# A four-layer network on one core: the last output projection joined to the last norm, the experts' results combined inside the last attention, norm statistics taken inside the feed-forwards

**Profiler page.** One profiled execution on the slowest core, in us unless ns is written; L12 is line 12 of the kernel. 1 busy time (PEld: TensorE's weight loads), 2 busy tenths in 40 slices (PEclk: granted clock), 3 DMA queues, 4 the chain that ended last, 5 costly groups with the idle time before them and its releaser, 6 DMA issues. The chain is left out here.

```text
span 4088.5 us, 66766 instructions
## 1 busy us (share of the span) xinstructions
PE 2876.8 (70%) x21419; PEld 1566.3 (38%) x21419; DVE 2340.1 (57%) x4688; ACT 1736.1 (42%) x4217; POOL 874.9 (21%) x1113
## 2 busy tenths in 40 slices
PE   3688855685557777787775577787778530968885
PEld 2344434453424444444442233333333230942221
DVE  5566577557756666666653445454445452148885
ACT  2355612221124555555552344444444301227775
POOL 3100022221134444444432100000000006022320
PEclk8788967786768899899897566676666655979998
DMA  5322120001000000000002777777777515753331
GB/s 162 57 51 54 37 82 1 1 1 46 1 9 19 19 10 19 19 10 19 19 10 84 188 187 194 193 194 192 187 196 193 132 44 166 204 113 58 66 61 38
DMA packets 467747, 340.98 MB, mean 83 GB/s; under 512 B 66466, under 2 KB 431452, under 8 KB 467428
## 3 DMA queue, kind: packets, MB, share of 16 engines
q1 hardware_dynamic: 446692, 309.01, 31.2%
q0 software_dynamic: 8928, 21.01, 1.9%
q10 hardware_dynamic: 11808, 7.08, 0.6%
HBM read 174.71 MB, written 146.81 MB: 79 GB/s over the span
## 5 line engine op out<-in xcount | busy, mean ns | idle before, releaser
L1191 DVE TENSOR_REDUCE a_soft_NM<-a_soft_s_ps 128x2 f32<-128x1024 f32 (+3 forms) x512 | 511.7, 1020 | 190.4 <-PE a_soft_s_ps L1126 120.6
L1228 ACT ACTIVATE a_soft_PTS<-a_soft_st_ps 128x512 f32<-128x512 f32 (+3 forms) x1024 | 458.1, 521 | 148.3 <-PE a_soft_st_ps L1102 102.9
L495 PE MATMUL a_soft_pt_ps<-net_ident,a_soft_PR 128*128 128x128 f32 x1280 | 328.3, 369 | 119.7 <-ACT a_soft_PTS L597 113.6
L643 ACT ACTIVATE a_soft_PR<-a_soft_s_ps,a_soft_least 128x128 f32<-128x128 f32 (+3 forms) x512 | 264.0, 527 | 340.0 <-DVE a_soft_least L618 234.6
L1097 PE MATMUL a_soft_st_ps<-a_soft_QS,a_soft_KS 50*128 50x512 bf16 (+4 forms) x1024 | 256.9, 357 | 61.9 <-ACT a_soft_PTS L1228 33.8
L495 PEld LDWEIGHTS a_soft_pt_ps<-net_ident,a_soft_PR 128*128 128x128 f32 x1280 | 182.8, 180 | 217.5 <-ACT a_soft_PR L643 157.1
L2377 PE MATMUL f_run_ps<-f_WQKV,f_run_HT 128*128 128x512 f32 x384 | 229.4, 688 | 19.1 <-POOL f_run_HT L2501 10.6
L1139 PE MATMUL a_soft_o_ps<-a_soft_PTS,a_soft_VR 128*32 128x512 f32 (+3 forms) x2048 | 239.7, 542 | 0.1
L2508 POOL TENSOR_TENSOR f_run_QK<-f_run_QK,w_RAW 128x512 f32<-128x512 f32 x128 | 163.3, 1276 | 351.4 <-DVE w_RAW L2563 349.2
L2701 ACT ACTIVATE f_run_PB<-f_run_ps,f_run_MX 128x128 f32<-128x128 f32 x512 | 180.3, 378 | 135.7 <-DVE f_run_MX L2585 135.7
L618 DVE CUSTOM_DVE_ANT_0 a_soft_s_ps<-a_soft_s_ps,a_soft_BIAS 128x128 f32<-128x128 f32 (+1 forms) x256 | 92.9, 363 | 205.4 <-PE a_soft_s_ps L540 170.9
(11 more groups left out here) (394 smaller groups left out, 6300.6 us busy)
## 6 DMA issues: line engine op xcount, KB each, us to landing
a_soft_BIAS<-skew_d SPq DMA_DIRECT2D x256, 191.0 KB, 4.2
band_d<-a_soft_PR SPq DMA_DIRECT2D x256, 191.0 KB, 3.7
skew_d<-a_soft_RS SPq DMA_DIRECT2D x128, 256.0 KB, 4.4
a_soft_PB<-band_d SPq DMA_DIRECT2D x128, 256.0 KB, 3.1
f_run_W<-in_L_ffn_w SPq DMA_DIRECT2D x72, 256.0 KB, 2.9
query_rows_d<-a_proj_PARTS SPq DMA_DIRECT2D x96, 128.0 KB, 3.6
key_rows_d<-a_proj_PARTS SPq DMA_DIRECT2D x96, 128.0 KB, 3.8
a_soft_QS<-query_rows_d SPq DMA_DIRECT2D x32, 384.0 KB, 9.0
```

The costliest lines, as they stand in the source:

```text
L495: last = pe.transpose(pt_ps[:, slot, kb * P:(kb + 1) * P], PR[:, n % NPR, OFF + kb * P:OFF + (kb + 1) * P], ident[:])
L643: act.activation(PR[:, n % NPR, OFF:OFF + width(j)], s_ps[:, n % 4, 0:width(j)], ACT.Exp, bias=least[:, n:n + 1], scale=-1.0).then_inc(pro ...
L1191: dve.tensor_reduce(NM[:, T % 2, j, p, :], s_ps[:, ring["s", a] % 2, :, 0:width(j)], AX.X, ALU.max, negate=True).then_inc(max_ready, 1)
L1228: act.activation(PTS[:, T % 2, 2 * p + par, kb, q0:S], st_ps[:, e % 3, q0:S], ACT.Exp, scale=scale).then_inc(probs_ready, 1)
```

**Starting point.**

| | us |
|---|---|
| median of 3 runs (lowest, highest) | 4088.51 (4087.85, 4097.94) |
| the profiled execution's own time | 4090.42 |
| its span, first to last instruction | 4088.5 |
| PE busy, DVE busy, ACT busy, POOL busy in the span | 2876.8, 2340.1, 1736.1, 874.9 |
| mean granted TensorE clock (1 is 2.4 GHz) | 0.795 |

**Patch.**

- `layernorm_stage`: the X loads move from SP's queue to ACT's; loads that the stage itself doesn't need (`late`) come after the others under a semaphore that only SP waits for. The square root comes before the four turned weights are copied. Each weight is turned into its own place, without a wait of PE on ACT.
- Statistics: in n1 and n2 the loop L173 is gone; `fp4_ffn` takes the four `bn_stats` of a batch after its addition to X.
- The third output projection: `project_out` is gone. n3 (`project=`) loads the sums of all 8 batches in the compact form, inverts them in one instruction, stores them, loads them spread, and then norms, projects, adds and takes `bn_stats` batch by batch. Wo is turned there, and a2_turn turns three weights. `shift` in a2_turn is now 128 x 8, and the addition reads it with stride 0 over the heads.
- `turned_attention`: the key tile is set in two halves as float32 (half as many elements), with `init_done` after each, VR is set by POOL, and the bias addition on POOL comes at t = 0.
- `combine` is inside the last attention: one DVE instruction in each of 8 steps for batches 0 to 6, and 8 after the loop for batch 7. The stores of 4 tiles go out batch by batch.
- The angles of layer 1 leave POOL in f0 and become 18 DVE steps in the first attention (t = 10 to 78, every fourth).

```diff
@@ layernorm_stage, SP
-            for b, src in enumerate(fill):
-                sp.dma_start(X[:, TB * b:TB * (b + 1), :], src).then_inc(x_loaded[b], 16)
+            if project is not None:
+                OD = H * (HD + 1) * S
+                for b in range(B):
+                    sp.dma_start(SC[:, b, :], bass.AP(heads_d.tensor, heads_d.offset + b * OD + HD * S, [[(HD + 1) * S, H], [S // HD, HD], [1, S // HD]])
+                                 ).then_inc(sums_loaded, 16)
+                for b in range(B):
+                    sp.dma_start(O[:, b, :], bass.AP(heads_d.tensor, heads_d.offset + b * OD, [[(HD + 1) * S, H], [S, HD], [1, S]])).then_inc(o_loaded[b], 16)
             for dst, src in loads:
                 sp.dma_start(dst, src).then_inc(loaded, 16)
+            for dst, src in late:
+                sp.dma_start(dst, src).then_inc(late_loaded, 16)
+            if project is not None:
+                sp.wait_ge(inverted, 1)
+                sp.dma_start(bass.AP(inverse_d.tensor, inverse_d.offset, [[S // HD, P], [H * S, B], [1, S // HD]]), SC[:]).then_inc(r_stored, 16)
+                sp.wait_ge(r_stored, 16)
+                for b in range(B):
+                    sp.dma_start(RB[:, b, :], bass.AP(inverse_d.tensor, inverse_d.offset + b * H * S, [[S, H], [0, HD], [1, S]])).then_inc(r_loaded[b], 16)
@@ layernorm_stage, DVE
+            if project is not None:
+                dve.wait_ge(sums_loaded, 16 * B)
+                dve.reciprocal(SC[:], SC[:]).then_inc(inverted, 1)
+                for b in range(B + 1):
+                    if b < B:
+                        dve.wait_ge(o_loaded[b], 16)
+                        dve.wait_ge(r_loaded[b], 16)
+                        dve.tensor_tensor(O[:, b, :], O[:, b, :], RB[:, b, :], ALU.mult).then_inc(normed, 1)
+                    if b >= 1:
+                        dve.wait_ge(y_ready, b)
+                        xs = X[:, TB * (b - 1):TB * b, :].rearrange("p a f -> p (a f)")
+                        dve.tensor_tensor(xs, y_ps[:, (b - 1) % 2, :], xs, ALU.add).then_inc(added, 1)
+                        dve.drain()
+                        for t in range(TB * (b - 1), TB * b):
+                            dve.bn_stats(st[:, t, :], X[:, t, :])
@@ layernorm_stage, ACT
+            for b, src in enumerate(fill):
+                act.dma_start(X[:, TB * b:TB * (b + 1), :], src).then_inc(x_loaded[b], 16)
+            if stats is not None:
+                act.wait_ge(var_ready, 1)
+                act.activation(rstd[:], var[:], ACT.Sqrt).then_inc(sd_ready, 1)
             if first_act is not None:
                 first_act(act)
...
@@ turned_attention
-            dve.memset(KN[:], 1.0)
-            dve.memset(VR[:], 0.0)
-            dve.drain()
-            dve.memset(VR[:, :, :, :, HD:HD + 1], 1.0).then_inc(init_done, 1)
+            for u in range(2):
+                dve.memset(KN[:, u, :].bitcast(F32), TWO_ONES).then_inc(init_done, 1)
...
+                if angles is not None and t >= 10 and t % 4 == 2 and (t - 10) // 4 < ANGLE_STEPS:
+                    dve.drain()
+                    angle_step(dve, (t - 10) // 4, *angles)
...
+                if fetch is not None and t >= 55 and (t - 55) // 32 < B - 1 and (t - 55) % 32 < 2 * TB:
+                    b, n = (t - 55) // 32, (t - 55) % 32
+                    combine(dve, fetch, b, n // TB, n % TB)
+            if fetch is not None:
+                for n in range(2 * TB):
+                    combine(dve, fetch, B - 1, n // TB, n % TB)
...
+def angle_step(dve, n, ang, kk, th, quarter):
+    if n < 2:
+        dve.tensor_scalar(ang[:, n, :], kk[:], th[:, n:n + 1], None, ALU.mult)
+        return
+    a, n = ang[:, (n - 2) // 8, :], (n - 2) % 8
+    kk = kk[:]
+    if n == 0:
+        dve.tensor_scalar(kk, a, float(1 / (2 * np.pi)), quarter[:, 0:1], ALU.mult, ALU.add)
...
+    elif n < 6:
+        dve.scalar_tensor_tensor(a, kk, -TWO_PI[n - 3], a, ALU.mult, ALU.add)
...
@@ fp4_ffn, add(b)
                 dve.tensor_tensor(xs, y_ps[:], xs, ALU.add).then_inc(y_added, 1)
+                dve.drain()
+                for t in range(TB * b, TB * (b + 1)):
+                    dve.bn_stats(stats[:, t, :], X[:, t, :])
@@ relative_attention
-                          [(skew_base[:], cst["skew_base"]), (shift[:].rearrange("p (h d) -> p h d", d=HD), bass.AP(pev.tensor, pev.offset, [[0, P], [0, H], [1, HD]]))])
+                          [(skew_base[:], cst["skew_base"]), (shift[:], bass.AP(pev.tensor, pev.offset, [[0, P], [1, HD]]))])
```

More of the change, by code:

```diff
@@ L138, in _, with layernorm_stage @@
             sp.wait_ge(loaded, 16 * len(pairs))
-def layernorm_stage(nc, stage, X, XN, XNT, ident, fill=(), loads=(), turns=(), first_pool=None, first_act=None):
+def layernorm_stage(nc, stage, X, XN, XNT, ident, fill=(), loads=(), late=(), turns=(), first_pool=None, first_act=None, stats=None,
+                    project=None):
     with Scope(nc, stage) as s:
-        st = s.sb("st", [P, NT, 6])
+        st = s.sb("st", [P, NT, 6]) if stats is None else stats
         mean, var, t1, rstd = (s.sb(n, [P, NT]) for n in ("mean", "var", "t1", "rstd"))
@@ L244, in _ @@
                 a, b = src.shape
-                if k >= 2:
-                    pe.wait_ge(w_copied, k - 1)
-                pe.transpose(w_ps[0:b, k % 2, 0:a], src, ident[0:a, 0:a]).then_inc(w_turned, 1)
+                pe.transpose(w_ps[0:b, k // 4, k % 4 * P:k % 4 * P + a], src, ident[0:a, 0:a]).then_inc(w_turned, 1)
+            if project is not None:
+                pe.wait_ge(w_copied, 1)
+                for b in range(B):
+                    pe.wait_ge(normed, b + 1)
+                    if b >= 2:
+                        pe.wait_ge(added, b - 1)
+                    for j in range(TB):
+                        last = pe.matmul(y_ps[:, b % 2, j * P:(j + 1) * P], O[:, b, j * P:(j + 1) * P], w_out, start=True, stop=True)
+                    last.then_inc(y_ready, 1)
             pe.sem_inc(xt_ready, 1)
@@ L895, in turned_attention @@
         normed, y_ready, added = s.sem("normed"), s.sem("y_ready"), s.sem("added")
-        fetched = s.sem("fetched")
+        fetched = [s.sem(f"fetched{b}") for b in range(B)] if fetch is not None else []
+        combined, out_stored = s.sem("combined"), s.sem("out_stored")
         if matrices:
@@ L1342, in ffn_rows, with fp4_ffn @@
     return pairs + [(RAW[:, 2, 0:FF], w_down)]
-def fp4_ffn(nc, stage, X, XN, ident, RAW, loads, between, clear=None, skew=None, turn=None):
+def fp4_ffn(nc, stage, X, XN, ident, RAW, loads, between, stats, clear=None, skew=None, turn=None):
     NBX, NBH = S // FP4_BLOCK, TB * FF // FP4_BLOCK
@@ L1372, in _ @@
                     pool.wait_ge(loaded, 16 * len(loads))
-                if b >= 1:
+                if b >= 1 and between is not None:
                     between(pool, b)
@@ L2741, in token_tiles, with causal_attention @@
     return a.rearrange("b (j p) f -> p (b j) f", p=P)
-def causal_attention(nc, X, XN, XNT, ident, cst, scratch, i, x_tiles, loads, clear_pads, matrices):
+def causal_attention(nc, X, XN, XNT, ident, cst, scratch, i, x_tiles, loads, late, clear_pads, matrices, ang, theta):
     with Scope(nc, "a0") as s:
```

257 lines of the change are left out of this document (106 added, 151 removed).

**After the run.** Change in run time: -2.4%.

| | before | after |
|---|---|---|
| median of 4 runs, us (lowest, highest) | 4090.76 (4087.85, 4097.94) | 3993.62 (3990.26, 3997.53) |
| profiled execution, its span | 4090.42, 4088.5 | 3997.53, 3995.8 |
| mean granted TensorE clock | 0.795 | 0.797 |

The ratio is 0.976 (95% interval 0.9743 to 0.9777): 97 us faster, where 118 were forecast. 3993.6 lies within the range given (3944 to 4008) and 24 above the predicted time. The median before has moved from 4088.5 to 4090.8, since a fourth run, of 4093.0, came with the result.

The account below looks back on a forecast made before the run. No single engine was taken to bound the whole; short stages wait for one chain. Gaps removed less instructions added gave 118.2 us off 4090.4: 3972.2, and 1.9 less for the median: 3970, range 3944 to 4008.

Parts of the forecast that it names:

- A: First norm: the square root waits for the variance alone, no longer behind the turned weights; gain 13 us (10 to 16).
- D: First feed-forward (f0): angles off POOL make DVE's instructions and the batches shorter; gain 15 us (10 to 17).
- E: Both feed-forwards: four `bn_stats` and a drain add 0.95 us a batch; cost 11.4 us (7 to 15).
- F: Norms n1 and n2: the loop of 32 instructions goes; gains 12.1 and 15.6, together 27.7 us (22 to 31).
- G: a2_turn: loading `shift` in 128 pieces, not 2048, starts the next stage earlier; gain 18.9 us (17 to 20).
- H: Output projection joined to n3: one reciprocal for eight, batches of 2.35 us; gain 34 us (28 to 38).
- B: Starts of first and last attention: a shorter set lets the key load go earlier; 6.4 us each, 12.8 (0 to 14).
- I: Last attention: combine steps exceed DVE's idle time by 1.1 us for 7 batches; cost 8 us (0 to 27).
- its rival: Last attention: DVE's combine waits for POOL's key copy, 3.6 us in five batches: 18, total 3988; chance 0.12.
- J: Tail after the last addition: eight instructions of 2.4 us in all, then the same 3.1; gain 16.7 us (14 to 18).
- The slow store: Joined norm: compact store of 1024 pieces of 256 B takes 10.3 us instead of 2.9; total 3978; chance 0.08.
- The clock rival: Third attention: granted clock stays at 0.5, stage 257 us longer; total 4227; chance 0.03.

Follow-up runs that it names:

- experiments 7 to 9: Changed kernel with, in turn: first feed-forward's angles on POOL (9.4 us longer); statistics in loops (feed-forwards 4.6, 4.3 shorter, norms 9.9, 15.9 longer); old `shift` tile (18.1 longer).
- experiment 1: Changed kernel with POOL's bias addition ahead of the first key copy in the last attention: median 3994.2 us, ratio 0.9743; last attention 471.2.
- experiment 2: Changed kernel with POOL's key copies of the third and later batches four steps later: median 3981.8 us, ratio 0.9712; last attention 462.3.
- experiment 4: Changed kernel with all 64 combine instructions and the 8 stores after the last attention's loop: median 3988.7 us, ratio 0.9717; last attention 466.1.
- experiment 6: Changed kernel with the eleven table loads of the joined norm on ACT's queue: stretch to the router 64.6 us where it was 65.5.
- 10: Changed kernel with the joined norm's tables, then its head output loads, on ACT's queue: stretch to the router 64.3 us, 1.2 shorter.
- 11: Changed kernel with bias addition before first key copy, combine steps spread over 56 to 77, joined norm's tables and head loads on ACT's queue: 3959.0 us, ratio 0.9646.
- 12: As 11, but head outputs are loaded on SP after the store of the inverse sums has landed: 3949.8 us, ratio 0.9646; stretch to the router 60.9.
- experiment 7: Changed kernel with layer 1's angles back on POOL in the first feed-forward, none in the first attention: feed-forward 9.4 us longer, period 21.74.

**Why the prediction was right, and where it was not.**

- **Came within 2.1 us:** A, D with E, F, G, H. Most removed a wait that ended a stage and could be read from one pair of rows: what the stage's last chain waited for, and what comes next. G and the size of D and E are shown by experiments 7 to 9. That A's gain is not from the queue is shown by 5, in which X is back on SP's queue and 10.5 of the 11.9 us stay; that it is from the place of the square root is read from the timeline, since the `late` loads and the new turning of the weights stayed in and were not tried alone. The sizes within were off in both directions: D was 13.6 for 15, E 4.6 + 4.3 for 6.7 + 4.7. In H the first spread load landed 21.8 us after the first load of sums, as forecast (its issues sum to 14.3 by the prices given, not 14.7, and took 15.0); most of the 2.0 us better is in the batches, 2.16 us each where 2.35 was taken.
- **F in the second norm, 10.1 for 12.1.** The step had POOL's table hold the second pair of batches. It held the first: DVE's ring waits for a signal that POOL gives only after its own opening work.
- **B in the first attention, 13.9 for 5.9 with C.** The key load alone gave the 6.4. Another 1.2 is that DVE starts sooner after the projection's end, 2.0 the time from the load to the first maxima, 4.1 the projection itself, whose engines' busy times are the same (27.7 and 27.9 us for PE) and which was 42.4 to 46.4 in the runs without any edit to it. The 8 us above the forecast are not explained, and no more than what this stretch varies by. The +4.5 in the third attention, whose instructions are unchanged, is not explained either: 1033.6 to 1040.6 in all runs with the change, 1029.3 in the profile before, with PE busy 760.6 and 756.2 us in it.
- **B in the last attention: the step that failed.** "POOL's bias addition moves to t = 0, where nothing of POOL is needed for many steps" asked who waits for POOL, and not who works beside it, and none of the rivals had it. There the move met DVE's cast: 8.4 us held, 10.3 in all (experiment 1). The 6.4 of the key load did come (PE's first scores 17.8 us into the stage where it was 25.2), and were lost again.
- **I, and its rival.** The step's own mechanism was right: without collisions the steps in a row cost 0.46 + 0.42 + 0.28 us a batch in their periods (experiment 2 against 4), some 8 us, as forecast. But the forecast took the collision as absent and gave it a chance of 0.12. It was present in five batches, as the rival said, at 5.3 us in most of them where the rival had 3.6; without it the stage is 19.2 us shorter (experiment 2), against its 18. The closeness of 19.2 and 18 is luck: 25.5 came back and 6 were lost elsewhere. With the 10.3 of the bias addition it makes 29.5 of the 30.5 us by which the last line missed.

  The trace before had enough to decide it. The copy there begins at 3759.93, when PE has ended step 63, the last of its batch, and DVE has ended 76 maxima and so stands in step 62, the last combine step. And the 2.10 us that the prediction took as its sign is of a `tensor_scalar` with one input; an instruction of the combine's kind stands in the local transformer of the same trace (L2599, `scalar_tensor_tensor`): 1.13 us from 1296.15, where it mostly takes 0.23, ending 0.08 after a `tensor_tensor` of POOL.

  The rule of the Trainium skill (SBUF — State Buffer, "SBUF: two separate sides") that the prediction set beside this rival, an exclusive lock on a port pair shared by VectorE and GpSimd, which VectorE needs for the two-port modes that a cast can take and, beside an instruction of GpSimd's that reads SBUF, for two SBUF inputs, agrees with three pairs of instructions in these runs: a cast of 16 columns under an addition, `X += part * gate` under a copy and under a multiplication; the maxima on PSUM pass. The rule does not fit every pair: DVE's 128x512 `tensor_tensor` on two SBUF tiles (L1288) keeps its 0.69 us at 621.23 inside POOL's `tensor_scalar` of 620.09 to 622.86, and takes 1.12 at 998.83 beside POOL's `tensor_tensor`. There the measurement decides; why the two differ is open.
- **J came** (2.4 us of combine after the last addition, as forecast), but I cost more than it brought: leaving the combine out of the loop was 15.4 faster (experiment 4).
- **The slow store** (the rival by 256 B pieces) did not come: 3.5 us for 256 KB, not 10.3. The trace before had stores of such pieces after all, 128 of them in 1.5 us (`inverse_sums_d<-a_soft_SC`), too few to tell 10 ns a piece from a fixed time. In experiments 6, 10, 11 and 12 the store's time went with the traffic beside it.
- **The clock rival** did not come: the third attention has 0.66 to 0.67 as before.
- **What was luck.** The range was wide enough for a collision, and the time lies nearer to the collision rival's 3988 than to the forecast's 3970. The loss of 30.5 us in the last attention was made up in part by 8 us in the first that no step had. The range's own ends mix two bases: the terms' extremes are taken from 4088.5 below (3941) and from 4090.4 above (4041), with step G's "none" left out.

**What to carry to other kernels.**

When work is moved to another engine or step, list not only who waits for it but what runs beside it on the engine with which it shares SBUF: an instruction of 0.2 us can stand for all that is left of the neighbour's. Put small instructions of VectorE into steps in which GpSimd has none, no more in a row than the slack of those steps. An added store that others wait for should go out before bulk loads, not beside them. And when two edits act on one stage, undoing one of them measures it only in the presence of the other.

**What the runs showed that was not expected.**

- A hold of 2.7 us on DVE came with 5.3 to 5.6 us in four of five periods and 4.0 in the fifth. PE stood without work for 3.3 us, and then its granted clock was 0.74 over the period, with the same matmuls at 0.61 for 0.39 us.
- A store of 256 KB was followed by what waits for it after 2.6 us alone, 3.5 when the last head load had been issued 4.8 us before, and 6.4 (experiment 6), 6.9 (10) and 7.3 (11) with 2 MB of loads issued just before or beside it, also when another engine's queue issued these.
- POOL's 2.77 and 2.35 us instructions beside DVE in a feed-forward hid 0.95 us of added DVE work for each batch (experiment 7: 21.74 and 21.75 us a batch).
